# Graph convolution and routed feed-forward: bias of the second layer moved from TensorE to VectorE, gathers asked for three turns ahead, overflow lists spread between turns

**Profiler page.** One profiled execution on the slowest core, in us unless ns is written; L12 is line 12 of the kernel. 1 busy time (PEld: TensorE's weight loads), 2 busy tenths in 40 slices (PEclk: granted clock), 3 DMA queues, 4 the chain that ended last, 5 costly groups with the idle time before them and its releaser, 6 DMA issues.

```text
span 3399.3 us, 79121 instructions
## 1 busy us (share of the span) xinstructions
PE 3120.1 (92%) x24170; PEld 3007.2 (88%) x24171; DVE 2451.0 (72%) x7768; ACT 1722.5 (51%) x3532; POOL 2068.1 (61%) x2361
## 2 busy tenths in 40 slices
PE   0999999999989999999999916799999999999998
PEld 0999999999989999999999915688888888888887
DVE  5788878888757999999999975455656555565654
ACT  2888888888865666666666601122222222222222
POOL 3556556556536666565665407776766767676776
PEclk9999999999999999999999957899999999999999
DMA  4666666666658888888888801211121111111111
GB/s 105 169 179 181 188 183 184 180 186 180 186 147 209 238 238 234 234 240 239 238 235 234 217 23 19 33 40 46 38 48 38 45 41 43 43 40 47 37 40 22
DMA packets 471191, 447.33 MB, mean 132 GB/s; under 512 B 171805, under 2 KB 426277, under 8 KB 471153
## 3 DMA queue, kind: packets, MB, share of 16 engines
q1 hardware_dynamic: 342721, 259.26, 27.2%
q0 software_dynamic: 126032, 184.50, 22.2%
q10 hardware_dynamic: 2400, 3.15, 0.3%
HBM read 317.76 MB, written 130.78 MB: 132 GB/s over the span
## 4 chain that ended last, share of the span: by engine, by line
PE 62%; POOL 12%; issue 12%; DMA 8%; DVE 5%; POOLq 0%; ACT 0%; DVEq 0%; SPq 0%; ACTq 0%
PE ps L1271 13%; PE ps L1259 13%; PE ps L1258 13%; PE ps L1257 13%; PE ps L1264 7%; POOL sb_X L382 6%; DMA sb_X<-result,sb_ig 6%; POOL sb_SG L382 4%; PE ps L1278 3%; DVE sb_XN L1001 2%; POOL rest_rows L468 1%; DVE sb_G L1025 1%; DVE sb_G L923 1%; POOL sb_pool_scrap L348 0%; PE ps L1376 0%
## 5 line engine op out<-in xcount | busy, mean ns | idle before, releaser
L382 POOL DMA_INDIRECT sb_GB<-hidden,sb_idx x500 | 517.6, 1035 | 176.2 <-issue 176.2
L382 POOL DMA_INDIRECT sb_G<-in_x,sb_idx x500 | 514.7, 1029 | 176.4 <-issue 176.1
L650 DVE TENSOR_TENSOR sb_U<-ps,sb_U 128x500 fp32r<-128x500 f32 x800 | 501.6, 670 | 158.7 <-ACT sb_U L1080 157.0
L1080 ACT ACTIVATE sb_U<-ps 128x500 fp32r<-128x500 f32 x800 | 436.5, 587 | 269.5 <-PE ps L1271 195.8
L1271 PE MATMUL ps<-sb_S,sb_GB 128*128 128x100 f32 x4000 | 481.2, 276 | 27.2 <-ACT sb_GB L1099 19.6
L1230 ACT ACTIVATE sb_GL<-ps,sb_fb_col 128x500 f32<-128x500 f32 x416 | 282.4, 679 | 441.1 <-PE ps L1411 430.6
L1271 PEld LDWEIGHTS ps<-sb_S,sb_GB 128*128 128x128 f32 x4000 | 468.7, 194 | 28.5 <-issue 17.6
L1257 PE MATMUL ps<-sb_f_hi,sb_U 128*125 128x256 f32 x1664 | 470.7, 283 | 3.6 <-DVE sb_U L1017 3.6
L1259 PE MATMUL ps<-sb_f_hi,sb_U 128*125 128x256 f32 x1664 | 470.2, 283 | 0.0
L1258 PE MATMUL ps<-sb_f_lo,sb_U 128*125 128x256 f32 x1664 | 468.9, 282 | 0.0
L1223 ACT ACTIVATE sb_CTH<-ps 128x500 fp32r<-128x500 f32 x106 | 56.9, 586 | 640.7 <-PE ps L1264 640.7
(11 more groups left out here) (272 smaller groups left out, 8948.9 us busy)
## 6 DMA issues: line engine op xcount, KB each, us to landing
sb_X<-in_x SPq DMA_DIRECT2D x200, 448.0 KB
hidden<-sb_O SPq DMA_DIRECT2D x100, 448.0 KB
sb_XN<-hidden SPq DMA_DIRECT2D x100, 448.0 KB
result<-sb_O SPq DMA_DIRECT2D x100, 448.0 KB
sb_X<-in_x SPq DMA_DIRECT2D x200, 52.0 KB
sb_edge_tab<-edge_records SPq DMA_DIRECT2D x500, 2.0 KB
sb_G<-in_x,sb_idx POOLq DMA_INDIRECT x500
sb_GB<-hidden,sb_idx POOLq DMA_INDIRECT x500
```

The source lines that it names most:

```text
L382: gp.indirect_dma_start(out=out_t[:, j], out_offset=None, in_=table, in_offset=bass.IndirectOffsetOnAxis(ap=offsets[:, j:j + 1], axis=0), ...
L650: v.tensor_tensor(lo[:, s, d, :], banks[bank][:, 0:GN], hi[:, s, d, :].bitcast(fp32), ALU.subtract).then_inc(e["lo"], 1)
L1080: s_.activation((XTH if own else ATH)[:, s, d, :], banks[bank][:, 0:GN], ACT.Copy).then_inc(e["hi"], 1)
```

**Starting point.**

| what | value |
|---|---|
| profiled execution | 3401.07 us, its span 3399.3 us |
| first matmul of the first feed-forward turn | at 2067.80 us of the span |
| turns of the feed-forward | 832 matmuls of L1409, 16 a turn: 52 |
| PE busy in 2050 to 2100 us, 2100 to 2150 us | 29.21 us, 42.26 us |
| PE busy in 3200 to 3400 us | 182.88 us |
| GpSimd's wait for results (L449 for L1025), 2200 to 3300 us | 131.7 us in 45 waits |
| longest chain, by engine | PE 62%, GpSimd 12%, issue 12%, DMA 8%, VectorE 5% |

**Task.**

```python
# x: 50000 x 256 fp32; 50000 edges (src, dst), sorted by dst; all layernorms without weights
x = x + gnn(layernorm(x), edges)          # two SAGE convolutions, 256 -> 256, relu between
h = layernorm(x)                          # 50000 x 256
weights = h @ wr + br                     # one router weight a row
sel = top_k(weights, 25000)[:24999]       # the rows that go through the feed-forward
y = gelu(h[sel] @ w1 + b1) @ w2 + b2      # 256 -> 1024 -> 256
x = x + h;  x[sel] += weights[sel] * y
```

**Change tried.** The bias of the second layer is no longer a matmul at the head of each tile. Right after the normalised rows VectorE makes `BB = BG + w * fb2` and copies the weights to `w_sel`; the result is made from these two, so that the base rows and statistics of turn n are free once its normalised rows and BB exist. The gather of turn n now waits for that of turn n - 2, and is issued before the scatter of turn n - 3. The 40 overflow columns, before written in two blocks around the gather of turn 2, are written four at a time after each of the first ten pairs of turns, and VectorE lists them eight at a time in the first five pairs.

```diff
@@ buffers @@
+        fb2_row = sb("fb2_row", [R, D])
-        BG, X2, YO = X[0:R], XN[0:R], G[0:R, :, 0:TN, :]
+        BG, X2, YO, BB = X[0:R], XN[0:R], G[0:R, :, 0:TN, :], O
+        w_sel = sb("w_sel", [R, 2, TN])
@@ gpsimd @@
                 if not first:
-                    pool.wait_ge(c["y"], 2 * n - 2)
+                    pool.wait_ge(c["x2"], n - 1)
                 gp.tensor_copy(ig[:, s, :], n_tab[:, ds(TN * n, TN)])
                 gp.tensor_copy(iq[:, s, :], q_tab[:, ds(TN * n, TN)]).then_inc(c["idx"], 1)
                 wait_apart(c["idx"], n + 1)
                 fetch(SG[:, s], stat_dram, iq[:, s], c[f"g{s}"])
                 fetch(BG[:, s], out, ig[:, s], c[f"g{s}"])
...
+            def pair(i):
+                fetch_selected(2 * i + 3, 1, i + 2)
+                store_selected(2 * i, 0)
+                fetch_selected(2 * i + 4, 0, i + 3)
+                store_selected(2 * i + 1, 1)
             pool.wait_ge(c["stat_out"], 16)
             fetch_selected(0, 0, 1, True)
             fetch_selected(1, 1, 1, True)
+            fetch_selected(2, 0, 2)
             pool.wait_ge(q["rest_out"], 16)
-            for m in range(OVER_OCTS - 2):
-                pool.wait_ge(c["over8"], 3 * m + 3)
-                list_over(range(m, m + 1))
-            fetch_selected(2, 0, 2, False)
-            pool.wait_ge(c["over8"], 3 * OVER_OCTS)
-            list_over(range(OVER_OCTS - 2, OVER_OCTS))
+            for i in range(2 * OVER_OCTS):
+                pair(i)
+                pool.wait_ge(c["over8"], 3 * (i // 2) + 3)
+                list_over(range(4 * i, 4 * i + 4))
...
-            store_selected(1, 0)
-            with pool.Fori(1, MAIN_OCTS - 1) as i:
-                fetch_selected(2 * i + 1, 1, i + 1, False)
-                store_selected(2 * i, 1)
-                fetch_selected(2 * i + 2, 0, i + 2, False)
-                store_selected(2 * i + 1, 0)
+            with pool.Fori(2 * OVER_OCTS, MAIN_OCTS - 2) as i:
+                pair(i)
...
@@ vector @@
             def norm_c(n, s, turn, first):
...
                     last = v.tensor_scalar(X2[:, s, k, :], BG[:, s, k, :], SG[:, s, k, 0:1], SG[:, s, k, 1:2],
                                            ALU.subtract, ALU.mult)
+                v.tensor_copy(w_sel[:, s, :], SG[:, s, :, 2])
+                for k in range(TN):
+                    last = v.scalar_tensor_tensor(BB[:, s, k, :], fb2_row[:, :], SG[:, s, k, 2:3], BG[:, s, k, :], ALU.mult, ALU.add)
                 last.then_inc(c["x2"], 1)
...
                 for k in (2 * m, 2 * m + 1):
                     last = v.scalar_tensor_tensor(YO[:, s, k, :], banks[6 + m][0:R, (k % 2) * D:(k % 2) * D + D],
-                                                  SG[:, s, k, 2:3], BG[:, s, k, :], ALU.mult, ALU.add)
+                                                  w_sel[:, s, k:k + 1], BB[:, s, k, :], ALU.mult, ALU.add)
...
-            next_over(0)
-            turn_c(0, 0, 0, True)
+            for i in range(2 * OVER_OCTS):
+                next_eight(i + 2)
+                turn_c(2 * i, 0, i, i == 0)
+                if i < OVER_OCTS:
+                    next_over(0, i)
+                turn_c(2 * i + 1, 1, i, i == 0)
...
@@ tensor @@
                     o = banks[6 + k // 2][0:R, (k % 2) * D:(k % 2) * D + D]
-                    t.matmul(o, ones_r[:, 0:R], bias_r[:, 2, :], start=True, stop=False)
                     for h in range(KH):
...
-                        last = three(o, HTH[:, h, at], HTL[:, h, at], f2_hi[:, h, :], f2_lo[:, h, :], h == KH - 1)
+                        last = three(o, HTH[:, h, at], HTL[:, h, at], f2_hi[:, h, :], f2_lo[:, h, :], h == KH - 1, h == 0)
```

More of the change, by code:

```diff
@@ L78, in gnn_ffn_kernel @@
         f2_hi, f2_lo = sb("f2_hi", [P, KH, D], f32r), sb("f2_lo", [P, KH, D], f32r)
[L79 to L82, removed]
+        bias_in = sb("bias_in", [2, 2, D])
+        bias_h = sb("bias_h", [2, 2, D])
+        bias_hi = sb("bias_hi", [2, 2, D], f32r)
+        bias_r = sb("bias_r", [P, 2, D], f32r)
         fb1_col = sb("fb1_col", [P, KH])
@@ L120, in gnn_ffn_kernel @@
         rest_f, steps_f = sb("rest_f", [1, REST_OCTS]), sb("steps_f", [1, OVER_MAX])
-        oct_n, over_n = sb("oct_n", [1, 1], i32), sb("over_n", [1, 1], i32)
+        oct_n, over_n = sb("oct_n", [1, 2], i32), sb("over_n", [1, 1], i32)
         run_end = sb("run_end", [R, 5])
@@ L367, in _ @@
             iota(lane[:, 1:2], [[0, 1]], NC, NC).then_inc(q["pool_const"], 1)
-            for n, t in enumerate((b1, b2, fb2)):
+            for n, t in enumerate((b1, b2)):
                 gp.dma_start(bias_in[:, n, :], t.rearrange("(a d) -> a d", a=1).broadcast_to([2, D])).then_inc(q["bias_ld"], 16)
+            gp.dma_start(fb2_row[:, :], fb2.rearrange("(a d) -> a d", a=1).broadcast_to([R, D])).then_inc(q["bias_ld"], 16)
             gp.dma_start(fb1_col[:, :], fb1.rearrange("(h p) -> p h", p=P)).then_inc(q["bias_ld"], 16)
@@ L442, in _, with fetch_selected @@
             repair(fb, True)
-            def fetch_selected(n, s, octs_made, first, rest=False):
+            def fetch_selected(n, s, octs_made, first=False, rest=False):
                 pool.wait_ge(c["rest_in" if rest else "tab8"], 32 * octs_made if rest else octs_made)
                 if not first:
-                    pool.wait_ge(c["y"], 2 * n - 2)
+                    pool.wait_ge(c["x2"], n - 1)
                 gp.tensor_copy(ig[:, s, :], n_tab[:, ds(TN * n, TN)])
@@ L453, in fetch_selected, with store_selected @@
                 fetch(BG[:, s], out, ig[:, s], c[f"g{s}"])
[L455 to L459, removed]
+            def store_selected(n, s):
+                pool.wait_ge(c["y"], 2 * n + 2)
+                gp.tensor_copy(isc[:, s, :], n_tab[:, ds(TN * n, TN)]).then_inc(c["sidx"], 1)
+                wait_apart(c["sidx"], n + 1)
                 for k in range(TN):
@@ L463, in store_selected, with list_over @@
                                           bounds_check=N - 1, oob_is_err=False).then_inc(c[f"sc{s}"], 16)
-            def list_over(made):
-                for k in range(OCT * made.start, OCT * made.stop):
+            def list_over(columns):
+                for k in columns:
                     gp.indirect_dma_start(out=rest_dram, out_offset=bass.IndirectOffsetOnAxis(ap=over_at[:, k:k + 1], axis=0),
@@ L475, in _ @@
             fetch_selected(1, 1, 1, True)
+            fetch_selected(2, 0, 2)
             pool.wait_ge(q["rest_out"], 16)
-            for m in range(OVER_OCTS - 2):
-                pool.wait_ge(c["over8"], 3 * m + 3)
-                list_over(range(m, m + 1))
-            fetch_selected(2, 0, 2, False)
-            pool.wait_ge(c["over8"], 3 * OVER_OCTS)
-            list_over(range(OVER_OCTS - 2, OVER_OCTS))
+            for i in range(2 * OVER_OCTS):
+                pair(i)
+                pool.wait_ge(c["over8"], 3 * (i // 2) + 3)
+                list_over(range(4 * i, 4 * i + 4))
             pool.wait_ge(c["octs"], 1)
             octs = pool.value_load(oct_n[0:1, 0:1], min_val=MAIN_OCTS + 1, max_val=MAIN_OCTS + REST_OCTS)
+            last_oct = pool.value_load(oct_n[0:1, 1:2], min_val=MAIN_OCTS, max_val=MAIN_OCTS + REST_OCTS - 1)
             overs = pool.value_load(over_n[0:1, 0:1], min_val=1, max_val=OVER_MAX)
@@ L487, in _ @@
                 with pool.Fori(1, overs) as i:
-                    pool.wait_ge(c["over8"], 3 * OVER_OCTS * (i + 1))
-                    pool.sem_inc(q["waited"], 1)
-                    list_over(range(OVER_OCTS))
-            store_selected(1, 0)
-            with pool.Fori(1, MAIN_OCTS - 1) as i:
-                fetch_selected(2 * i + 1, 1, i + 1, False)
-                store_selected(2 * i, 1)
-                fetch_selected(2 * i + 2, 0, i + 2, False)
-                store_selected(2 * i + 1, 0)
-            with pool.Fori(MAIN_OCTS - 1, octs) as i:
-                fetch_selected(2 * i + 1, 1, MAIN_OCTS, False)
-                store_selected(2 * i, 1)
+                    for m in range(OVER_OCTS):
+                        pool.wait_ge(c["over8"], 3 * OVER_OCTS * i + (3 * m + 3))
+                        pool.sem_inc(q["waited"], 1)
+                        list_over(range(OCT * m, OCT * m + OCT))
+            with pool.Fori(2 * OVER_OCTS, MAIN_OCTS - 2) as i:
+                pair(i)
+            last = MAIN_OCTS - 2
+            fetch_selected(2 * last + 3, 1, MAIN_OCTS)
+            store_selected(2 * last, 0)
+            fetch_selected(2 * last + 4, 0, 1, False, True)
+            store_selected(2 * last + 1, 1)
+            with pool.Fori(MAIN_OCTS, octs) as i:
+                fetch_selected(2 * i + 1, 1, i + (1 - MAIN_OCTS), False, True)
+                store_selected(2 * i - 2, 0)
                 fetch_selected(2 * i + 2, 0, i + (2 - MAIN_OCTS), False, True)
-                store_selected(2 * i + 1, 0)
-            store_selected(2 * octs, 1)
+                store_selected(2 * i - 1, 1)
+            for s in range(2):
```

(38 more changed lines are left out.)

**Effect.** Faster: a run takes 3.0% less time than it did.

| | median | lowest to highest |
|---|---|---|
| kernel before | 3400.68 us | 3399.38 to 3401.62 |
| kernel after | 3297.10 us | 3296.34 to 3299.93 |

The ratio is 0.9697 (95% interval 0.9685 to 0.971): 103.6 us less, inside the range of 3270 to 3312 us and 8 us above the forecast 3289.

A forecast was written before the change was run, and what follows sets the result against it. The prediction took TensorE to bound the feed-forward. From 3401 us it took 74 for shorter turns and 46 for the start, and added 8 for overflow lists and the clock: 3289 us, between 3270 and 3312.

The forecast's parts named there:

- TensorE sets the pace of the kernel before: Feed-forward: TensorE, busy 192.7 of 200 us, was taken as the limit, at 24.4 us a turn.
- The bias matmul: Second layer of the feed-forward: it delays its neighbour by 0.12 us four times a turn, so removal saves 0.48 us.
- The wait for rows: Feed-forward: TensorE's wait for normalised rows, 0.95 us a turn, should vanish with gathers a turn further ahead.
- The per-turn term: Feed-forward: a turn falls from 24.4 to about 23.0 us, 74 us saved over 52 turns.
- The start: First turns of the feed-forward: overflow columns stand before the gathers, losing about 50 us; spreading them saves 46 us.
- The lists between turns: First ten pairs: four columns make GpSimd's work 49 us against TensorE's 46; 8 us charged, including the clock at the start.
- The other side: All 52 turns: GpSimd's DMAs stretch by a quarter to 27 us a turn, about 3480 us; chance of slower 0.02.

**Why the prediction was right.**

**The main cause.** The time fell because the gather of a turn no longer waits for results. Before, a turn was one closed loop: results, gather (about 15 us of GpSimd), landing, normalised rows, transposes, the last second-layer tile of the turn in hand, results, 24.72 us round; TensorE stood still once in each turn for the normalised rows, 42.8 us in 1100. Afterwards that wait is 2.5 us in 1000, and a turn is TensorE's own 23.07 us. Three runs show that the loop was the limit. With the bias matmul taken out of the kernel before and nothing else gained (its VectorE replacement placed behind the signal for the transposes), TensorE had 25 us less to do and the kernel got only 5.1 us faster, 3387.2 beside 3392.3 us. With the early gathers and spread lists but the bias matmul kept, it took 3314.8 us, 76 us faster than the kernel before beside it. And with the early gathers and the bias on VectorE, but the overflow lists in front as before the change, it took 3323.6 us with turns of 23.09 us, some 63 us less than the same without early gathers (3387.2 us, turns of 24.49). No run separates the two halves of the early gathers, the buffer freed sooner and the place ahead of the scatter.

Over its 52 turns the feed-forward became 106 us shorter: 61 us by the wait in each turn, 25 by the bias matmul, 34 by the start, less 10 for overflow lists and other long turns afterwards and 4 because the last turns of before were short already.

**That TensorE sets the pace of the kernel before** was the prediction's first statement, read from 192.7 busy us of 200, and it missed: the loop did. The forecast held because the two savings that it added up come together in this change; for the bias move alone the same addition gives 25 us, and the run gave 5.1.

**The bias matmul, forecast at 0.48 us a turn: right, but only together with the early gathers.** Putting it back into the changed kernel gave turns of 23.54 and 23.55 us against 23.06 and 23.07, 0.48 us. Taken out of the old kernel with BB made ahead of the signal for the transposes, it cost 152 us: the loop got 1.7 us longer, the pause 2.9 us, and behind each such pause TensorE ran at a granted clock of 0.50 for some 3.4 us, a turn of 27.8 us. The parts of the change are not a sum of independent terms: the new VectorE work is free only because early gathers took it off the loop. The prediction counted it by VectorE's share of busy time alone, which was right for the whole change and would have been badly wrong for its half.

**The wait for rows, forecast at 0.95 us a turn: the size was off.** A turn became 1.65 us shorter, of which the matmul is 0.48; the wait was worth 1.17 us, 61 us over 52 turns. The idle column holds less than that: 42.8 us over 44.5 turns are 0.96. TensorE's timeline shows the rest, before (the first three lines) and after (the last three):

```profile
2569.91 0.28 PE L1259 MATMUL ps<-sb_f_hi,sb_U 128*125 128x256 f32 x1
2571.18 1.07 PE L1264 MATMUL ps<-sb_ident,sb_XN 125*128 125x125 f32 x8 [1.00 <-DVE sb_XN L1001]
2572.01 0.36 PE L1419 MATMUL ps<-sb_bias_r,sb_ones_r 128*125 128x256 f32 x1
...
2653.62 0.28 PE L1279 MATMUL ps<-sb_f_hi,sb_U 128*125 128x256 f32 x1
2653.74 1.02 PE L1284 MATMUL ps<-sb_ident,sb_XN 125*128 125x125 f32 x8
2654.52 0.36 PE L1277 MATMUL ps<-sb_f_hi,sb_U 128*125 128x256 f32 x1
```

Without a pause the transposes start 0.12 us behind the last matmul; here they start 1.27 us behind it, 1.15 more, of which the column counts 1.00, since it begins only where the matmul's record of 0.28 us ends. The eight transposes then take 0.83 us for 0.78. So a pause costs some 0.2 us more than its idle time: 0.96 + 0.2 is the 1.17 measured. The per-turn term was 86 us instead of 74.

**The start, forecast at 46 us: too much.** The whole difference between the feed-forward, 1331 us, and 52 turns, less 10 us for the tail, was taken as the start's loss: about 50 us, of which 46 went into the sum without a word on the other 4. The turn in it, 1100 us over 45 gathers or 24.4 us, was too short; by the marks it is 24.72, and the same working gives 36 us. That fits what was measured: the first four turns of the old kernel are 37 us too long, those of the new one 2.6, so 34 us were gained. The cause stands: with the 40 overflow columns put back ahead of the gathers of the third and fourth turn, turns of 30.5 and 41.1 us return and the kernel takes 3323.6 us.

**The lists between turns, forecast to cost 8 us: right in cause and place, a little low.** Four columns add 6 us to 43 us of GpSimd's work in a pair, against TensorE's 46, so that GpSimd slips behind until its lead is used up. It was, at the tenth pair: turns of 25.56 and 28.31 us, 6 us lost over five turns and some 4 us in shorter pieces before and after. With two columns a pair over twenty pairs these turns take 23.1 to 23.8 us. The late piece that stopped TensorE was not only the gathered rows, as I had it, but also the scatter that had to free the result's buffer, 3.2 to 3.6 us of wait at a time.

The misses are of both signs: 12 us too little on the pace, 12 too much on the start, 2 too little for what the lists give back, and 4 for the last turns of before, which were shorter than its mean. That the first two cancel is luck, and the 8 us between forecast and result say little about the terms.

**The other side**, GpSimd's DMAs stretched by a quarter, did not occur: 1403 ns for 1398, 1359 for 1464 and 1232 for 1208.

**What to carry to other kernels.**

Where an engine that is 96% busy (192.7 of 200 us here) still has one wait in each turn, follow that wait round: if it comes back to the results of an earlier turn, the loop sets the pace, and trimming the busy engine only makes the wait longer. Free the input buffer early, by making beforehand all that the end of the turn needs of it, and put any new work behind the signal that the loop waits for until the loop has been cut. Side work between the turns must fit what the engine has free per turn, or the lead that prefetching gives is only borrowed: compare work with pace over the whole stretch, and count the lead.

**What the runs showed of the hardware that was not expected.**

Pauses of TensorE of 1.0 to 1.2 us a turn in the mean, 1.6 at most, left the granted clock at 1.00, in the kernel before and in the one with the transposes signalled ahead of BB. With BB made ahead of that signal the pauses were 2.9 us in the mean, and the clock fell to 0.50 right behind the one shown (and behind the next, of 3.0 us), for some 3.4 us; the mean over 1100 us was 0.93. So a wait that grew by 1.9 us made the turn 3.1 us longer. A pause costs more than its idle time in the profile: 1.20 us more from matmul to matmul where 1.00 is recorded. And the same kernel took different times in two sets of runs: before 3400.7 and 3392.3 us, the change 3297.1 and 3293.6; whether the chip makes that isn't shown.
